# A vision tower on eight cores: probabilities turned in pairs of 64 queries, one block for the whole program, expert weights spread through DRAM

## The chip, the cores and the metric

One Trainium2 chip, eight NeuronCores, one launch. Each core runs the same program on its own inputs; nothing is exchanged between cores. The time is the device time of the slowest core in microseconds (us). In the profile PE is TensorE's matmul side, PEld its weight loads, DVE VectorE, ACT ScalarE, POOL GpSimd, SPq the queue of SyncE, from which every DMA of this kernel is issued.

## What is computed

A tower of four layers over 1024 tokens of 64 features for each of two batch items, in float32:

```
h = L0_tok(x)                              # patches, a DFT and a 64-wide embedding
h = h + L0_attn(layernorm(h))              # softmax(x W x^T / 8) x, 1024 x 1024
h = h + L0_ffn(layernorm(h))               # 16 experts, SwiGLU, hidden 128, top 2
h = h + L1_attn(layernorm(h))              # attention with a relative bias, then layernorm
h = h + L1_ffn(layernorm(h))               # 8 experts, gelu, top 2
h = h + L2_attn(layernorm(h))              # 4 encoder layers with linear attention, 8 heads
h = h + L2_ffn(layernorm(h))               # 6 experts of three matrices, top 2
h = h + L3_attn(layernorm(h))              # 8 heads, 64 features each
h = h + L3_ffn(layernorm(h))               # shared MLP + 4 experts, top 2
```

Four cores share a batch item. Each computes all 1024 tokens as far as the third layer and, from L3_attn on, only its own 256 queries.

## The kernel before

Tokens lie on partitions as `h[128, 8, 64]`: eight tiles of 128 tokens (NT = 8), in two halves of four (G = 2). `tw.xt[128, 512]` holds the normed tokens turned, features on partitions, even tiles in the rows 0 to 63 and odd tiles in 64 to 127, so that products with K = 64 go in pairs to the two row halves of TensorE. A float32 product is issued as two matmul instructions; a transpose is one. `ps` is PSUM with eight banks of 512.

**Stages and blocks.** Every stage opens a block of its own (`nc.Block()`): five instruction streams, one for each engine. At the end of a block all five engines, SyncE's queue too, wait for each other; then the next block's streams begin. There are seventeen blocks and sixteen joints between them: embed_stage; norm_stage and the stage behind it for seven of the branches; encoder_layers_stage, which norms for itself; store_stage. In the trace these joints are seen as an engine waiting for "PEq L503", "PEq L616", "PEq L254", "PEq L1646", "PEq L1759" or "PEq L2098". Within a block the order is by semaphores, with a counter for each (`Signal`, whose `passed` moves its base on when a stage is over).

**norm_stage** takes moments (L416), subtracts the mean (L439), takes the root on POOL (L432), scales (L470), turns the rows on TensorE (L569) and copies them to `xt`, the first half by ACT (L551), the second by DVE (L535). The first half of the moments has often been taken in the stage before (`following.begin`). TensorE fills the wait with products on a tile called idle (L236, `keep_warm`): three, three more after the first moments, three after the last. Where there is a Router, the experts' weights of each token are worked out by DVE (L1311 to L1389), turned by TensorE (L1240) and copied to `tw.ct` by DVE (L1393) and ACT (L1269).

**attention_stage** goes over units of 128 queries: 8 units in a0 (layer 0) and a1 (layer 1), 16 in a3 (layer 3). In step i TensorE makes the scores of unit i (S, L649: two products on the two row halves, 128x1024 scores over two of four banks), turns the probabilities of unit i-2 (T, L664: eight 128x128 transposes into the banks 4 and 5), and, from step 6 on, adds a quarter of a group's values (V, L682: four products on the two column halves). In the last steps only T and V, then only V are left. DVE takes the maximum (L758) and its negative (L761), ACT the exponential (L723). Bank 4 goes to `prob_t` by DVE (L771), bank 5 by ACT (L712); in a1, where DVE adds the bias to the scores (L748), ACT copies both (L710, L712). T of unit u waits for the exponential of u and, bank by bank, for the copies of u-1. V of a group waits for all copies of the group.

**swiglu_experts_stage** goes over the 16 experts of layer 0. The step of expert e on TensorE is: spread the weights of expert e+2 over the rows (L1672: one 128x512 product of the selector `sel128` with `tw.ct`, both rounded to fp32r with the rest in a second row), the first products of expert e+4 (L1442, two), the weighted products of expert e+1 (L1442 on `xs`, two), and the sum over hidden units of expert e (L1688, two). DVE multiplies the hidden units (L1724) and, from PSUM, tokens by spread weights (L1714). SyncE starts the loads of `mid`, `late` and `bias_strips` (L1656, L1657) when this stage's block begins.

Of the kernel before, what the change touches and what calls it, by code (L numbers as in the profile page):

```python
# [21 lines left out]
F32 = mybir.dt.float32  # L22
# [6 lines left out]
P = 128  # L29
# [4 lines left out]
D = 64  # L34
# [169 lines left out]
class Tower:  # L204
# [27 lines left out]

    def keep_warm(self, bank, products):

        for _ in range(products):
            self.nc.tensor.matmul(self.ps[:, bank, :], self.idle[:, 0:P], self.idle[:, :], start=True, stop=True)  # L236


def embed_stage(tw, x, wk, early, full, row):
# [14 lines left out]
    with ExitStack() as ctx:  # L254
# [7 lines left out]
        block = ctx.enter_context(nc.Block())  # L262
# [25 lines left out]
        def _(act):  # L288
# [7 lines left out]
            nc.scalar.copy(h[:, TPG:NT, :].rearrange("p t j -> p (t j)"), ps[:, TURN + 1, 0:TPG * D])  # L296
# [38 lines left out]
        def _(dve):  # L335
# [13 lines left out]
            nc.vector.tensor_copy(h[:, 0:TPG, :].rearrange("p t j -> p (t j)"), ps[:, TURN, 0:TPG * D])  # L349
# [14 lines left out]
class Norm:  # L364
# [116 lines left out]
    def rows(self, dve, x, b_first):  # L481

        for b in range(self.begun, self.halves):
            self.tile_moments(dve, x, b, b_first + b)
        for b in range(self.begun, self.halves):
            self.centre(dve, x, b, b_first + b)
# [6 lines left out]
def norm_stage(tw, src, affine=None, keep=None, router=None, load=None, norm=None, warm=3, own=False):  # L493
# [8 lines left out]
    IDLE = 1  # L502
    with ExitStack() as ctx:  # L503
# [6 lines left out]
        block = ctx.enter_context(nc.Block())  # L510
# [14 lines left out]
        def _(dve):  # L525
            norm.rows(dve, src, 0)
# [36 lines left out]
        def _(pe):  # L563
            norm.keep_warm(pe, IDLE, 0, warm, True)
            for i in range(H):

# [23 lines left out]
def attention_stage(tw, name, groups, QT, scale, query, keys, value, post, bias_strips, finish, out, beside=None,  # L590
# [25 lines left out]
    with ExitStack() as ctx:  # L616
# [10 lines left out]
        block = ctx.enter_context(nc.Block())  # L627
# [4 lines left out]

        @block.tensor
        def _(pe):
            opening.products(pe)
            for i in range(U + 2 * UG + 5):
# [16 lines left out]
                if 2 <= i < U + 2:  # L653
# [43 lines left out]
        def _(act):  # L697
            opening.copies_even(act)
            for i in range(U + 2 * UG + 5):
                opening.keep_even(act, i)  # L700
                if 2 <= i < U + 2:
# [6 lines left out]
                    if bias_strips is not None:  # L708

                        nc.scalar.copy(prob_t[:, g % 2, j, 0:4, nt * P:(nt + 1) * P],  # L710
                                       ps[:, T_BANK, :].rearrange("p (a b) -> p a b", a=4)).then_inc(pt_first.sem, 1)
                    nc.scalar.copy(prob_t[:, g % 2, j, 4:8, nt * P:(nt + 1) * P],  # L712
                                   ps[:, T_BANK + 1, :].rearrange("p (a b) -> p a b", a=4)).then_inc(pt_second.sem, 1)
# [20 lines left out]
        def _(dve):  # L734
            opening.copies_odd(dve)
            for i in range(U + 2 * UG + 5):
# [27 lines left out]
                if bias_strips is None and 2 <= i < U + 2:  # L764
# [4 lines left out]
                    if g >= 2 and u % UG == 0:  # L769
                        dve.wait_ge(o_ready.sem, o_ready(g - 1))  # L770
                    nc.vector.tensor_copy(prob_t[:, g % 2, j, 0:4, nt * P:(nt + 1) * P],  # L771
                                          ps[:, T_BANK, :].rearrange("p (a b) -> p a b", a=4)).then_inc(pt_first.sem, 1)
# [350 lines left out]
class Router:  # L1123
# [5 lines left out]
    def __init__(self, tw, experts, gate, bias, second_softmax, selectors, ups, next_func, hidden=None, own=False,  # L1129
# [7 lines left out]
            tw.counter(x) for x in ("rt_made", "rt_step", "rt_exp", "rt_turned", "rt_cleared"))  # L1137
        self.hidden_made, self.hidden_kept = tw.counter("rt_hidden_made"), tw.counter("rt_hidden_kept")
# [5 lines left out]
        self.LAST = 14 if second_softmax else 11  # L1144
# [5 lines left out]
    def place(self, ctx):  # L1150
# [18 lines left out]
        self.table = tw.sb("rt_table", [P, 1], ctx=ctx)  # L1169
# [61 lines left out]
    def turn(self, pe):  # L1231

        nc, tw = self.tw.nc, self.tw
        for g in range(self.halves):
# [8 lines left out]
    def exponentials(self, act):  # L1243
# [23 lines left out]
        for g in range(1, self.halves, 2):  # L1267
            act.wait_ge(self.turned.sem, self.turned(g + 1))
            nc.scalar.copy(tw.ct[:, self.w * g:self.w * g + self.w], tw.ps[:, self.TURN + g, 0:self.w])  # L1269
# [1639 lines left out]
```

## Time and profile before

| what | value |
|---|---|
| time, median of 3 runs | 394.85 us (392.68, 394.85, 415.85) |
| profiled execution | 394.68 us; span of its slowest core, core 6: 392.8 us |
| spans of the eight cores | 384.8 to 392.8 us |
| PE busy | 343.6 us, 87% of the span, 2101 matmuls |
| DVE, ACT, POOL busy | 208.5, 165.1, 53.5 us |
| DMA | 14.56 MB, nearly all ahead of 98 us |

The profile is of core 6. A matmul's row in a timeline has its start, then how long the burst lasted; the end of a matmul is modelled, with a tail behind the streaming, so bursts overlap in the list, and the cost of a burst is read from its start to the start of the next. TensorE's granted clock is 2.4 GHz in most of the span and 1.2 GHz in a few stretches; the page's clock row shows them in tenths of full speed, and its busy rows show PE at 8 or 9 tenths nearly everywhere outside the encoder (188 to 284 us):

```profile
PE   5878998999997999589788897998798889999985
...
PEclk9998999999999999899999688699999999999999
DMA  7992000891000000100000000000000000000000
```

### The profile page before, as it was taken

The page shows a single profiled execution, that of the slowest core. Times are in us where ns is not written, and L with a number is a line of the kernel's source. Part 1 is how long each engine was busy: PE and PEld are TensorE (multiplying, and loading weights), DVE is VectorE, ACT ScalarE, POOL GpSimd, SP SyncE. Part 2 cuts the span into 40 slices and gives each one's busy share as a digit, 9 for nine tenths or more (in the row PEclk, how much of TensorE's full clock was granted, in tenths as well). Part 3 has the DMA queues.
Part 4 walks back from the last instruction along what each step waited for, and adds up shares of the span by engine and source line. Part 5 has one row for each costly group of instructions (what it writes and reads, how often), then busy time and mean ns, then how long its engine had stood idle before and what let it go on. Part 6 is the DMA issues. An engine that isn't in the chain of part 4 may idle for free. (4 is left out here: it accounts for less than half of the span.)

```text
span 392.8 us, 5655 instructions; the slowest of 8 cores (384.8 to 392.8 us)
## 1 busy us (share of the span) xinstructions
PE 343.6 (87%) x2101; PEld 199.3 (51%) x2101; DVE 208.5 (53%) x602; ACT 165.1 (42%) x307; POOL 53.5 (14%) x77
## 2 busy tenths in 40 slices
PE   5878998999997999589788897998798889999985
PEld 4734554333324456444565665766554455555652
DVE  1056727655565852665654537447344368666242
ACT  1116716233311894150556554365553137555321
POOL 0020023000002020500522112222200110000120
PEclk9998999999999999899999688699999999999999
DMA  7992000891000000100000000000000000000000
GB/s 177 224 248 97 2 3 1 189 397 57 0 2 1 0 2 0 53 3 0 2 1 2 0 3 0 2 0 2 0 1 2 0 0 3 0 2 0 2 1 8
DMA packets 4391, 14.56 MB, mean 37 GB/s; under 512 B 910, under 2 KB 3342, under 8 KB 3852
## 3 DMA queue, kind: packets, MB, share of 16 engines
q1 hardware_dynamic: 4364, 14.20, 13.6%
q8 instruction: 17, 0.28, 0.3%
q14 instruction: 10, 0.08, 0.1%
HBM read 14.13 MB, written 0.07 MB: 36 GB/s over the span
## 5 line engine op out<-in xcount | busy, mean ns | idle before, releaser
L236 PE MATMUL ps<-idle 128*128 128x512 f32 x167 | 54.4, 454 | 12.0 <-PEq L616 5.3
L432 POOL TENSOR_TENSOR ln_rstd<-ln_widened,minus_half 128x4 f32<-128x4 f32 (+1 forms) x31 | 31.9, 1036 | 201.9 <-DVE ln_widened L425 201.9
L236 PEld LDWEIGHTS ps<-idle 128*128 128x128 f32 x167 | 32.4, 207 | 23.5 <-issue 13.8
L664 PEld LDWEIGHTS ps<-w_full,a_prob 128*128 128x128 f32 x256 | 28.2, 143 | 22.8 <-issue 11.9
L758 DVE TENSOR_REDUCE a_raw_max<-ps 128x1 f32<-128x1024 f32 x24 | 29.4, 1224 | 16.7 <-PE ps L649 16.3
L664 PE MATMUL ps<-w_full,a_prob 128*128 128x128 f32 x256 | 35.6, 283 | 1.0 <-ACT a_prob L723 0.3
L682 PE MATMUL ps<-a_prob_t,xn 128*64 128x256 f32 x256 | 32.9, 388 | 0.2 <-issue 0.2
L649 PE MATMUL ps<-xt,a_q 64*128 64x512 f32 x96 | 27.5, 654 | 3.1 <-ACT a_prob L723 3.0
L712 ACT COPY a_prob_t<-ps 128x512 f32<-128x512 f32 x32 | 18.9, 590 | 25.3 <-PE ps L664 25.3
L723 ACT ACTIVATE a_prob<-ps,a_nmax 128x1024 f32<-128x1024 f32 x24 | 26.9, 1120 | 4.7 <-DVE a_nmax L761 4.6
L1468 ACT ACTIVATE x_silus<-ps 128x1024 f32<-128x1024 f32 x16 | 16.1, 1022 | 30.0 <-PE ps L1442 30.0
L1724 DVE TENSOR_TENSOR x_hid<-x_silus,ps 128x1024 f32<-128x1024 f32 x16 | 19.5, 1221 | 16.4 <-PE ps L1442 15.1
L682 PEld LDWEIGHTS ps<-a_prob_t,xn 128*64 128x64 f32 x256 | 16.4, 136 | 9.9 <-issue 3.5
L771 DVE COPY a_prob_t<-ps 128x512 f32<-128x512 f32 x24 | 16.4, 683 | 4.3 <-PE ps L664 4.3
L1442 PE MATMUL ps<-xt,early 64*128 64x512 f32 x64 | 17.6, 636 | 0.5 <-ACT x_silus L1468 0.5
L1688 PE MATMUL ps<-x_hid,w_full 128*64 128x512 f32 x64 | 17.3, 618 | 0.4 <-DVE x_hid L1724 0.4
L1442 PE MATMUL ps<-x_xs,early 64*128 64x512 f32 x64 | 16.9, 605 | 0.0
L820 POOL TENSOR_TENSOR h<-h,a_y 128x128 f32<-128x128 f32 x12 | 5.5, 456 | 74.8 <-DVE a_y L801 74.3
L1856 DVE TENSOR_TENSOR xp_hid<-xp_a,ps 128x1024 f32<-128x1024 f32 x7 | 8.5, 1220 | 9.7 <-PE ps L1776 9.6
L1714 DVE TENSOR_TENSOR x_xs<-xt,ps 128x512 f32<-128x512 f32 x16 | 11.0, 687 | 4.0 <-PE ps L1672 3.7
L649 PEld LDWEIGHTS ps<-xt,a_q 64*128 64x128 f32 x96 | 7.6, 188 | 10.9 <-issue 5.4
L2243 ACT ACTIVATE xt<-ps,w_full 128x256 f32<-128x256 f32 x12 | 6.8, 564 | 14.2 <-PE ps L2338 13.8
(248 smaller groups left out, 553.1 us busy)
## 6 DMA issues: line engine op xcount, KB each, us to landing
bias_strips<-in_toeplitz SPq DMA_DIRECT2D x1, 4096.0 KB, 20.6
w_full<-in_full SPq DMA_DIRECT2D x1, 2109.0 KB, 23.0
early<-in_early SPq DMA_DIRECT2D x2, 1028.0 KB, 15.8
mid<-in_mid SPq DMA_DIRECT2D x2, 866.0 KB, 8.4
series<-in_x SPq DMA_DIRECT2D x4, 256.0 KB, 8.4
series<-in_x SPq DMA_DIRECT2D x2, 320.0 KB, 6.1
qk_rows<-in_qk SPq DMA_DIRECT2D x1, 512.0 KB, 4.6
series<-in_x SPq DMA_DIRECT2D x2, 192.0 KB, 8.5
```

Source lines behind the costliest of these rows:

```text
L236: self.nc.tensor.matmul(self.ps[:, bank, :], self.idle[:, 0:P], self.idle[:, :], start=True, stop=True)
L432: pool.tensor_tensor(self.rstd[:, t], self.widened[:, t], self.tw.minus_half[:, t], ALU.pow)\
L649: mm = nc.tensor.matmul(ps[:, S_BANK + 2 * (i % 2) + r, :], query(g, j, nt)[row], keys[row, :], start=True, stop=True)
L664: mm = nc.tensor.transpose(ps[:, T_BANK + half, k * P:(k + 1) * P], prob[:, u % 2, (4 * half + k) * P:(4 * half + k + 1) * P], tw.w("ident"))
L682: mm = nc.tensor.matmul(ps[64 * j:64 * j + 64, O_BANK + g % 2, 0:Q], value(members[j], 2 * (w % 4) + w // 4), prob_t[:, g % 2, j, w, :], s ...
L712: nc.scalar.copy(prob_t[:, g % 2, j, 4:8, nt * P:(nt + 1) * P], ps[:, T_BANK + 1, :].rearrange("p (a b) -> p a b", a=4)).then_inc(pt_secon ...
L723: nc.scalar.activation(prob[:, i % 2, :], source, ACT.Exp, bias=nmax[:, i:i + 1], scale=scale, accum_out=total[:, g, nt, j:j + 1]).then_in ...
L758: nc.vector.tensor_reduce(raw_max[:, i:i + 1], source, AX.X, ALU.max, negate=True)\
L771: nc.vector.tensor_copy(prob_t[:, g % 2, j, 0:4, nt * P:(nt + 1) * P], ps[:, T_BANK, :].rearrange("p (a b) -> p a b", a=4)).then_inc(pt_fi ...
L1442: mm = nc.tensor.matmul(tw.ps[:, bank + r, :], tw.early[row, first:first + H0], tokens[row, :], start=True, stop=True)
L1688: mm = nc.tensor.matmul(ps[D * r:D * r + D, Y, :], tw.w("l0_w3")[:, e * D:(e + 1) * D], hid[:, e % 2, r * BANK:(r + 1) * BANK], start=(e = ...
L1724: nc.vector.tensor_tensor(hid[:, e % 2, :], silus[:, e % ups.buffers, :], tw_banks(tw, ups.second_bank(e)), ALU.mult)\
```

## The change

**One block.** `tw.block` is opened once; every stage adds its streams to it, so that no joint is left. What the joints ordered is now ordered by waits on counters: DVE's moments wait for the tokens (`wait_rows`: `tokens_made`, `y_added`, `h_added`), TensorE's attention for the two copies of `xt` (`wait_turned`), the expert stages for the two copies of `ct` (`wait_weights`), the store for the last sum. In the norm stage behind the encoder the idle products go to bank 3 instead of 1, and TensorE's transposes wait for ACT's copy of `h`.

**Turning in pairs.** T is now sixteen transposes of 64 queries by 128 keys: for each of eight key tiles one on the row half 0 to 63 into bank 4 and one on 64 to 127 into bank 5. Both banks are complete only at the end, and T waits for both copies of the unit before at once. The copies have the same number of elements.

**Layer 0's weights.** `ct0` and `sel128` are plain float32, the Router for this stage drops its last two steps on DVE (L1384, L1389). The experts 0 to 2 (BY_PRODUCT = 3) are spread by a float32 product, which is two matmul instructions in place of one. For 3 to 15, SyncE writes `ct` (256 KB) to DRAM, waits for it, and reads each expert's two rows back, each repeated over 64 partitions (2 x 128 KB an expert, 26 DMAs); DVE then multiplies from SBUF. The loads of `mid`, `late` and `bias_strips` stand behind them in SyncE's queue.

```diff
+    def wait_turned(self, pe):
+        first, last = self.counter("ln_xt_copied"), self.counter("ln_xt_last")
+        pe.wait_ge(first.sem, first(0))
+        pe.wait_ge(last.sem, last(0))
+    def wait_weights(self, engine):
+        first, second = self.counter("rt_first_kept"), self.counter("rt_second_kept")
+        engine.wait_ge(first.sem, first(0))
+        engine.wait_ge(second.sem, second(0))
...
-        block = ctx.enter_context(nc.Block())
+        block = tw.block
...
-            norm.rows(dve, src, 0)
+            norm.rows(dve, src, 0, wait_rows)
...
-            norm.keep_warm(pe, IDLE, 0, warm, True)
+            norm.keep_warm(pe, idle, 0, warm, True)
             for i in range(H):
+                if left:
+                    pe.wait_ge(left.sem, left(i - 1))
...
-                    for half in range(2):
-                        if u >= 1:
-                            copied = pt_second if half else pt_first
-                            pe.wait_ge(copied.sem, copied(u))
-                        for k in range(4):
-                            mm = nc.tensor.transpose(ps[:, T_BANK + half, k * P:(k + 1) * P],
-                                                     prob[:, u % 2, (4 * half + k) * P:(4 * half + k + 1) * P],
-                                                     tw.w("ident"))
-                        mm.then_inc(p_turned.sem, 1)
+                    if u >= 1:
+                        pe.wait_ge(pt_first.sem, pt_first(u))
+                        pe.wait_ge(pt_second.sem, pt_second(u))
+                    for k in range(NT):
+                        for half in range(2):
+                            mm = nc.tensor.transpose(ps[:, T_BANK + half, k * D:(k + 1) * D],
+                                                     prob[rows_of(half), u % 2, k * P:(k + 1) * P], tw.w("ident")[rows_of(half), rows_of(half)])
+                            if k == NT - 1:
+                                mm.then_inc(p_turned.sem, 1)
...
-                    nc.scalar.copy(prob_t[:, g % 2, j, 4:8, nt * P:(nt + 1) * P],
-                                   ps[:, T_BANK + 1, :].rearrange("p (a b) -> p a b", a=4)).then_inc(pt_second.sem, 1)
+                    nc.scalar.copy(prob_t[:, g % 2, j, :, nt * P + D:(nt + 1) * P],
+                                   ps[:, T_BANK + 1, :].rearrange("p (a b) -> p a b", a=NT)).then_inc(pt_second.sem, 1)
...
+            tw.wait_weights(sp)
+            sp.dma_start(tw.spread_rows, tw.ct[:, :]).then_inc(weights_out, 16)
+            sp.wait_ge(weights_out, 16)
+            for e in range(BY_PRODUCT, E0):
+                for r in range(2):
+                    sp.dma_start(rows[D * r:D * r + D, e - BY_PRODUCT, :],
+                                 tw.spread_rows[D * r + e:D * r + e + 1, :].to_broadcast([D, BANK]))\
+                        .then_inc(spread_landed[e], 16)
...
-                if e + 2 < E0:
+                if e + 2 < BY_PRODUCT:
                     spread_over_rows(e + 2)
...
-                nc.vector.tensor_tensor(xs[:, e % 2, :], tw.xt[:, :], ps[:, SPREAD, :], ALU.mult).then_inc(scaled.sem, 1)
+                if e < BY_PRODUCT:
+                    dve.wait_ge(spread.sem, spread(e + 1))
+                    weights = ps[:, SPREAD, :]
+                else:
+                    dve.wait_ge(spread_landed[e], 32)
+                    weights = rows[:, e - BY_PRODUCT, :]
+                nc.vector.tensor_tensor(xs[:, e % 2, :], tw.xt[:, :], weights, ALU.mult).then_inc(scaled.sem, 1)
```

## Rows read from the trace of the kernel before

**Rows 1.** Spans and mean granted clock of the cores: the fastest and the slowest.
```profile
core 4: 384.8 us, clock 0.990
...
core 6: 392.8 us, clock 0.965
```

**Rows 2.** Timeline, PE, one step of a3: start us, us, engine, line, xcount.
```profile
341.29 1.13 PE L649 MATMUL ps<-xt,a_q 64*128 64x512 f32 x4
342.35 1.09 PE L664 MATMUL ps<-w_full,a_prob 128*128 128x128 f32 x8
343.37 1.08 PE L682 MATMUL ps<-a_prob_t,xn 128*64 128x256 f32 x8
344.38 1.13 PE L649 MATMUL ps<-xt,a_q 64*128 64x512 f32 x4
```

**Rows 3.** Timeline, PE, small matmuls: pairs on row halves, and a 64-row transpose.
```profile
320.53 0.68 PE L1086 MATMUL ps<-w_full 64*64 64x64 f32 x16
321.14 1.13 PE L649 MATMUL ps<-xt,a_q 64*128 64x512 f32 x4
...
194.96 0.46 PE L2384 MATMUL ps<-w_full,en_ek 64*128 64x64 f32 x4
...
199.40 1.12 PE L2445 MATMUL ps<-en_cw,en_qt 64*128 64x64 f32 x16
```

**Rows 4.** Timeline, DVE, maxima of two units apart in a3's first steps.
```profile
324.52 1.23 DVE L758 TENSOR_REDUCE a_raw_max<-ps 128x1 f32<-128x1024 f32 x1 [0.33 <-PE ps L649]
...
328.85 1.22 DVE L758 TENSOR_REDUCE a_raw_max<-ps 128x1 f32<-128x1024 f32 x1 [0.23 <-PE ps L649]
```

**Rows 5.** Timeline, ACT, exponentials of neighbouring units in a1.
```profile
142.25 1.19 ACT L723 ACTIVATE a_prob<-a_logits,a_nmax 128x1024 f32<-128x1024 f32 x1
...
144.34 1.20 ACT L723 ACTIVATE a_prob<-a_logits,a_nmax 128x1024 f32<-128x1024 f32 x1
```

**Rows 6.** Timeline, PE, one step of layer 0's experts.
```profile
74.32 0.50 PE L1672 MATMUL ps<-ct,sel 128*128 128x512 f32 x1
74.75 1.13 PE L1442 MATMUL ps<-xt,early 64*128 64x512 f32 x4
75.71 1.02 PE L1442 MATMUL ps<-x_xs,early 64*128 64x512 f32 x4
...
77.68 0.49 PE L1672 MATMUL ps<-ct,sel 128*128 128x512 f32 x1
```

**Rows 7.** Timeline, PE: two float32 products of 128x512.
```profile
290.96 1.96 PE L1552 MATMUL ps<-xp_a,w_full 128*128 128x512 f32 x4
```

**Rows 8.** SyncE: one issue from the timeline, one load to its landing from the DMA view.
```profile
71.38 0.60 SPq L1657 DMA_DIRECT2D bias_strips<-in_toeplitz  x1
...
qk_rows<-in_qk SPq DMA_DIRECT2D x1, 512.0 KB, 4.6
```

**Rows 9.** Timeline: a hand-over inside a block, then one across a joint.
```profile
61.40 0.37 ACT L551 COPY xt<-ps 128x256 f32<-128x256 f32 x1 [1.09 <-PE ps L569]
61.82 1.09 PE L1217 MATMUL ps<-early,xt 64*128 64x16 f32 x16
...
68.21 0.37 ACT L1269 CAST ct<-ps 128x256 fp32r<-128x256 f32 x1
68.87 0.47 PE L1672 MATMUL ps<-ct,sel 128*128 128x512 f32 x1 [1.04 <-PEq L503]
```

**Rows 10.** Timeline, DVE, joint behind layer 0's experts.
```profile
122.20 0.41 DVE L1736 TENSOR_TENSOR h<-h,ps 128x256 f32<-128x256 f32 x1
123.52 0.50 DVE L416 BATCH_NORM_STATS2 ln_moments<-h 128x6 f32<-128x128 f32 x2 [0.91 <-PEq L1646]
```

**Rows 11.** Timeline, PE, idle products and transposes behind the joints after a1 and the encoder.
```profile
163.50 3.49 PE L236 MATMUL ps<-idle 128*128 128x512 f32 x9 [4.30 <-PEq L616]
...
284.25 2.31 PE L236 MATMUL ps<-idle 128*128 128x512 f32 x9 [2.17 <-PEq L2098]
286.39 0.60 PE L569 MATMUL ps<-w_full,xn 128*128 128x128 f32 x4
```

More of the change, by code:

```diff
@@ L490, in passed, with norm_stage @@
             s.passed(halves)
-def norm_stage(tw, src, affine=None, keep=None, router=None, load=None, norm=None, warm=3, own=False):
+def norm_stage(tw, src, wait_rows, affine=None, keep=None, router=None, load=None, norm=None, warm=3, own=False, idle=1, left=None):
     nc = tw.nc
     turned, xt_copied, xt_last = tw.counter("ln_turned"), tw.counter("ln_xt_copied"), tw.counter("ln_xt_last")
-    IDLE = 1
     with ExitStack() as ctx:
@@ L509, in norm_stage @@
             router.place(ctx)
-        block = ctx.enter_context(nc.Block())
+        block = tw.block
         def pair_of(k):
@@ L626, in attention_stage, with rows_of @@
             logits = tw.sb(name + "_logits", [P, 2, N], ctx=ctx)
-        block = ctx.enter_context(nc.Block())
+        block = tw.block
         def parts(u):
             return u // UG, u % UG // QT, u % QT
+        def rows_of(half):
+            return slice(D * half, D * half + D)
         @block.tensor
         def _(pe):
+            tw.wait_turned(pe)
             opening.products(pe)
@@ L1378, in choose @@
             wait_step(b, hits + 2)
-            done(b, nc.vector.tensor_tensor(both[:, half(b)], c2[:, half(b), 0], c2[:, half(b), 1], ALU.add))
-        for b in range(self.halves):
+            if self.paired:
+                done(b, nc.vector.tensor_tensor(self.parts(b, 0)[0], self.by_pair(c2[:, half(b), 0]),
+                                                self.by_pair(c2[:, half(b), 1]), ALU.add))
+            else:
+                done(b, nc.vector.tensor_tensor(both[:, half(b)], c2[:, half(b), 0], c2[:, half(b), 1], ALU.add))
+        for b in range(0 if self.paired else self.halves):
             wait_step(b, hits + 3)
@@ L1384, in choose @@
             done(b, nc.vector.tensor_copy(high.bitcast(F32R), whole))
-        for b in range(self.halves):
+        for b in range(0 if self.paired else self.halves):
             wait_step(b, hits + 4)
@@ L1645, in swiglu_experts_stage @@
     IDLE = 2
+    weights_out = nc.alloc_semaphore("x0_weights_out")
+    spread_landed = {e: nc.alloc_semaphore(f"x0_landed{e}") for e in range(BY_PRODUCT, E0)}
     with ExitStack() as ctx:
+        rows = tw.sb("x0_rows", [P, E0 - BY_PRODUCT, BANK], ctx=ctx)
         hid = tw.sb("x0_hid", [P, 2, 2 * BANK], ctx=ctx)
         yt = tw.sb("x0_yt", [P, BANK], ctx=ctx)
-        block = ctx.enter_context(nc.Block())
+        block = tw.block
         @block.sync
         def _(sp):
+            tw.wait_weights(sp)
[6 more added lines that the diff above has]
+                        .then_inc(spread_landed[e], 16)
             for raw, src in later:
@@ L2298, in _ @@
                 act.wait_ge(following.centred.sem, following.centred(b + 1))
-                nc.scalar.copy(by_pair(h[:, tiles(b), :]), sums(2 * LAYERS - 1, b))
+                nc.scalar.copy(by_pair(h[:, tiles(b), :]), sums(2 * LAYERS - 1, b)).then_inc(h_kept.sem, 1)
         @block.gpsimd
@@ L2602, in vit_tower_kernel @@
         tw.bias_added = nc.alloc_semaphore("bias_added")
+        tw.tokens_made = [nc.alloc_semaphore(f"tokens_made{b}") for b in range(G)]
         tw.qk_landed = nc.alloc_semaphore("qk_landed")
         a3 = tw.sb("a3", [P, HEADS, P])
+        qk_rows = tw.sb("qk_rows", [P, 2, HEADS // 2, P])
+        tw.table = tw.sb("table", [P, 1])
         tw.xn = tw.sb("xn", [P, NT, D])
@@ L2730, in store_stage, with _ @@
 def store_stage(tw, h, out):
-    with tw.nc.Block() as block:
-        @block.sync
-        def _(sp):
-            sp.dma_start(out.rearrange("(p k) j -> p (k j)", k=NTO), h[:, 0:NTO, :].rearrange("p k j -> p (k j)"))\
-                .then_inc(tw.out_landed, 16)
-            sp.wait_ge(tw.out_landed, 16)
+    block = tw.block
+    @block.sync
+    def _(sp):
+        added = tw.counter("x_yadded")
+        sp.wait_ge(added.sem, added(0))
+        sp.dma_start(out.rearrange("(p k) j -> p (k j)", k=NTO), h[:, 0:NTO, :].rearrange("p k j -> p (k j)"))\
+            .then_inc(tw.out_landed, 16)
+        sp.wait_ge(tw.out_landed, 16)
 def twice(a):
```

101 lines of the change are left out of this document (64 added, 37 removed).

## The prediction

> **What bounds the kernel now.** I read the cores first. The slowest, core 6, takes 392.8 us at a mean clock of 0.965, the fastest 384.8 at 0.990 [rows 1]. A core at 1.2 GHz for a share x of its span has a mean of 1 - x/2, so core 6 spent 27.5 us there (2 x 0.035 x 392.8), core 4 7.7 us. The 19.8 us more cost 8.0 us, 0.4 us each. One stretch of some 10 us more or less on the slowest core moves the time by 4 us; I keep core 6 as it is and put this into the range. My sum is made against the profiled execution: span 392.8, time 394.7, 1.9 us around it. The runs' median is 394.85.
>
> Then the timeline of TensorE by stage, with the gaps' releasers. Outside the encoder, which the change leaves alone but for its two ends, it works burst after burst. In a3 a full step goes scores, transposes, values, scores: 1.06 + 1.02 + 1.01 = 3.09 us, without a gap [rows 2]. In a3's first steps, still without values, VectorE decides: its maxima lie 4.33 us apart for two units with 0.56 us of waiting between them [rows 4]. In a1 ScalarE has 2.09 us of work a unit back to back, an exponential and both copies [rows 5]. In layer 0's experts TensorE is full again, 3.36 us a step, of which the spread takes 0.43 (74.32 to 74.75) [rows 6]. The rest is joints, where all engines stand for 0.3 to 1 us [rows 9, 10].
>
> **The change, part by part.**
>
> *Transposes.* The trace has no pair of 64-row transposes. The exact form on one half only is L2384: four in 0.46 us, of which about 0.22 is the last one's tail, so 0.06 to 0.08 us each [rows 3]. What a pair on both halves costs is seen with small products: sixteen 64x64 (L1086), in pairs, take 0.61 us from their start to the next burst's (320.53 to 321.14), the entry and exit of the tiling in it; sixteen L2445, also in pairs and with 128 columns of float32 weights each, last 1.12 us less a tail of some 0.2, so 0.9 to 1.0 [rows 3]. The first is nearest, as its cadence is that of L2384; I take 0.61 for a T burst, bounds 0.61 and 1.0, against 1.02 now. A second gain: scores and transposes now stand in one tiling. Next to a burst of another tiling the two products of a score burst take 1.06 us [rows 2], and the same form next to its own kind 0.96 (L1442, 74.75 to 75.71) [rows 6]. A full step becomes 0.96 + 0.61 + 1.01 = 2.58 us, 0.51 less, with the upper bound for T 0.12 less.
>
> a3 has nine steps with scores and values behind the first one: 9 x 0.51 = 4.6. The first such step gains 0.4 and the last two, without scores, 0.35 each. The four before it fall from 2.17 to at best 1.9 + 0.2 of hand-over, as VectorE decides; their gain, some 0.3, is half lost again where T now waits for both copies. Sum for a3 5.8. VectorE with 4.33 - 0.56 = 3.77 us for two units, and ScalarE with its 1.9, stay below 2 x 2.58, so TensorE goes on deciding. a0 has only four steps with values; in its last two T waits for VectorE's copy, which comes behind a maximum that starts with the scores' end, so it gains 1.3 and not 2. In a1 ScalarE's 2.09 and the wait of T for both of its copies (until now the second bank's copy ran beside the first four transposes) leave 0.8. Together 7.9 us; with the upper bound for T 2.
>
> A rule speaks against this. The Trainium skill (TensorE: Matmul & The Clock Gate, section on the 56 ns gap) says that with hardware decode off the sequencer spends about 62 ns on each matmul, which binds once the array work is shorter. By it sixteen transposes take 0.99 us, nothing is won, and the sum would end near 380. This trace does not agree: sixteen L1086 took 0.61 us, 38 ns each [rows 3].
>
> *Layer 0's experts.* Thirteen spreads go: 13 x 0.43 = 5.6 us [rows 6]. Three stay and become float32: two such products lasted 1.96 us (L1552), 0.98 each [rows 7], 0.55 more than now, 1.65 in all. Net 3.9. A step is then 2.93 us; VectorE has 1.22 + 0.69 in it and does not decide. The two steps saved on VectorE in the Router gain nothing, because ScalarE's activations end at 68.2 and only then copies its half of `ct` [rows 9]. The cover of the new DMAs: `ct` is there at 68.6 (68.21 + 0.37). 512 KB landed 4.6 us after its issue [rows 8], so 256 KB should be out by 71 to 73.3 and the first pair back by 73.5 to 77.5. Expert 3's rows are used behind VectorE's work for expert 1, near 76.5: by three float32 spreads, first products and two weighted ones after 68.6. So it is just covered, at worst 1 us late, once. After that SyncE issues a pair in 2 x 0.60 us [rows 8] and 2.93 are needed. The loads of `mid`, `late` and `bias_strips` move behind 26 issues, 16 us; they ended near 98 of the span and are used from 127 on. The wait of SyncE for the write holds only these.
>
> *Joints.* Inside a block a consumer starts 0.05 us behind a copy's end (61.77 to 61.82), across a joint 0.29 (68.58 to 68.87) [rows 9]. There are twelve of this kind, 0.28 to 0.63 each, 4.25 in all; less 12 x 0.05, 3.6 us go. At three joints, behind experts of the layers 0, 1 and 2, the next instruction is VectorE's own, and it stood 0.91 us (122.61 to 123.52) [rows 10]: 2.7 less 0.15, 2.5 us. Behind the encoder, TensorE was free at 282.1 but began its nine idle products at 284.25, and the transposes queued behind them until 286.39 [rows 11]. Now the nine start at once and end near 284.4, and the rows are ready about then, as the root ends at 283.9: 1.9 us. Behind a1, the nine idle products were issued after a gap of 4.30 us, ran at 1.2 GHz (3.49 us against 2.31) and held the transposes [rows 11]; six now run ahead in the gap, so 0.8 more. Joints together 8.8 us. Bounds: 4.5, if each joint gives back half (idle products issued at the wrong place, other waits in their stead), and 10.
>
> *Sum.* 7.9 + 3.9 + 8.8 = 20.6 us. Span 372.2, time 374.1 us.
>
> **The rivals.**
>
> *Transposes gain nothing* (a pair doesn't overlap, or each half waits for its 128 columns of weights as L2445 does): T stays 1.0, attention gives 2 instead of 7.9, 380 us. For it: no row has such a pair, and L2445's cadence [rows 3]. Against it: L2384 alone is already twice as quick as that. 13%.
>
> *Joints give back half*: 4.3 us less, 378.4. For it: the idle products are queued ahead of transposes, and what now starts earlier may stand behind them. 10%.
>
> *Clock*: the slowest core gets a stretch at 1.2 GHz more (378) or less (370); TensorE has less to do in the attentions, and the stages come earlier. It spreads the forecast rather than replacing it; 12% beyond it.
>
> *Slower: rows out of DRAM come late.* Place: VectorE's wait for expert e's rows, behind which its own multiplication of hidden units stands, and TensorE behind that. If a pair came only every x us, thirteen steps would take 13 (x - 2.93) more. From x = 4.5 all is lost, at 5.2 the time is 374.1 + 29.5 = 403.6. Against it: 512 KB came in 4.6 us with its latency [rows 8], a pair is 256 KB, and pairs are queued without waits. 2%.
>
> **How the numbers follow.** All three parts as worked out: 60%, 374, itself 371 to 377. The rest of 3% is for what I don't see. The range 369 to 381 takes in half of the clock's case and both smaller gains. About 2% is what a measurement of this kernel can tell from no change, so faster means below 387: the forecast and the first three rivals are, 95%. Within 2% needs late rows of 4 to 5 us: 3%. Slower 2%.
>
> **What the profile after would show.** In a3 the step from scores to scores at 2.5 to 2.6 us, sixteen transposes in 0.5 to 0.6; 1.0 there means the first rival. An expert's step at 2.93, no wait of VectorE on a DMA. No waits for "PEq L503" or the like; VectorE's L416 behind L1736 after 0.05 us. The span from the encoder's last sums to L569 shorter by 2 us. I am wrong if VectorE or ScalarE gaps grow in the attentions, if a wait on `rows` shows, or if PE's clock is lower in the attentions.

## The result and the profile after

The changed kernel takes 373.62 us in the median of four runs (372.6 to 378.07), the kernel before beside it 393.76: a ratio of 0.953, 95% interval 0.942 to 0.964, so it is faster by 20.1 us. Forecast were 374.1 us and a range of 369 to 381. The profiled execution took 373.82 us, the span of its slowest core 371.8.

The cores view of the changed kernel, as [rows 1], with its fastest and slowest core:

```profile
core 1: 371.8 us, clock 0.963
...
core 6: 364.8 us, clock 0.984
```

By 2 x (1 - clock) x span core 1 spent 27.5 us at 1.2 GHz, as much as core 6 of the kernel before, so the gain isn't one of the clock. Where no core is named, the lines below are of a run's slowest core. Timeline of PE, one step of a3; the scores are now L669, the transposes L684, the values L702:

```profile
320.02 1.13 PE L669 MATMUL ps<-xt,a_q 64*128 64x512 f32 x4
320.98 0.66 PE L684 MATMUL ps<-w_full,a_prob 64*128 64x64 f32 x16
321.57 1.08 PE L702 MATMUL ps<-a_prob_t,xn 128*64 128x256 f32 x8
322.58 1.13 PE L669 MATMUL ps<-xt,a_q 64*128 64x512 f32 x4
```

Against [rows 2] scores fell from 1.06 to 0.96 us, transposes from 1.02 to 0.59, and the step from 3.09 to 2.56. Timeline of PE, layer 0's experts with the last float32 spread (L1718) and one full step:

```profile
67.78 1.12 PE L1718 MATMUL ps<-ct,sel 128*128 128x512 f32 x2
68.83 1.13 PE L1476 MATMUL ps<-x_xs,early 64*128 64x512 f32 x4
...
70.90 1.13 PE L1476 MATMUL ps<-xt,early 64*128 64x512 f32 x4
71.86 1.02 PE L1476 MATMUL ps<-x_xs,early 64*128 64x512 f32 x4
72.82 1.08 PE L1735 MATMUL ps<-x_hid,w_full 128*64 128x512 f32 x4
73.83 1.13 PE L1476 MATMUL ps<-xt,early 64*128 64x512 f32 x4
```

The step is 2.93 us, against 3.36 in [rows 6]; a float32 spread costs 1.05. Timelines of SyncE and of VectorE in the same stage: the write, the first reads, and the first multiplication from SBUF:

```profile
63.52 0.33 SPq L1693 DMA_DIRECT2D spread_rows<-ct  x1
67.34 4.20 SPq L1697 DMA_DIRECT2D x_rows<-spread_rows  x7
...
72.70 0.69 DVE L1767 TENSOR_TENSOR x_xs<-xt,x_rows 128x512 f32<-128x512 f32 x1 [1.40 <-DMA x_rows<-spread_rows]
```

VectorE waits 1.40 us for expert 3's rows, TensorE does not: it wants them weighted at 74.79, and they are ready at 73.39. Timeline of PE behind the encoder: first the two rows of the kernel before that stand on either side of those in [rows 11], the last sums (L2478) and the products behind the transposes (L1201):

```profile
281.47 0.61 PE L2478 MATMUL ps<-w_full,en_yt 128*128 128x128 f32 x4
...
287.23 1.13 PE L1201 MATMUL ps<-xt,mid 64*128 64x256 f32 x8 [0.24 <-ACT xt L551]
```

And the changed kernel, with the last sums, the nine idle products, the transposes and the same products (L1222):

```profile
270.45 0.61 PE L2535 MATMUL ps<-w_full,en_yt 128*128 128x128 f32 x4
270.81 2.32 PE L248 MATMUL ps<-idle 128*128 128x512 f32 x9
272.97 0.38 PE L585 MATMUL ps<-w_full,xn 128*128 128x128 f32 x2
...
274.35 1.13 PE L1222 MATMUL ps<-xt,mid 64*128 64x256 f32 x8 [0.39 <-ACT xt L565]
```

From the last sums to the transposes there are 2.52 us where there were 4.92, and no joint is in them. To the products behind them there are 3.90 us where there were 5.76, 1.9 less.

**How kernels are compared here.** In most executions of `e1_old_turns` to `e8_two_products`, and of the kernel before beside them, the cores of one die or both had a lower clock over most of the span (medians of 386 to 399 us, against 412 to 413), so medians differ for reasons outside the kernels. I therefore fit a line through the spans of all cores of all runs of a kernel against their mean clock (the comparable cores, those over 0.945), and read it at 0.970; this is what "at equal clock" means below. Every core runs the same program, so this uses 24 to 56 spans a kernel, with a standard error of 0.1 to 0.2 us. For the kernel before it gives 390.9, 390.5 and 390.4 us in three sets of runs, for the changed kernel 369.1 and, run again, 369.2. So 21.3 us are gained at equal clock; the 20.1 us of the medians differ from it by less than their interval.

The second measure is the time of a stage, on each core from one anchor of TensorE to the next, less 0.4 us for each us at 1.2 GHz in it; the table has the medians over the cores, each kernel's own sum of stages below. The 0.4 is a mean and does not fit every stage: from a1's end to the Router's scores the changed kernel takes 9.2 us on each core, whether 6.8 or 10.2 us at 1.2 GHz begin there, so what the columns differ by in that row is mostly the correction. The sum of the changed kernel profiled again is 360.3. Sums are therefore good to about 1 us, a3 and layer 0's experts alone to about 0.1, the other stages to some 0.4.

| stage, us at 2.4 GHz | before | after | old turns | blocks | products | sequence |
|---|---|---|---|---|---|---|
| start to a0's first scores | 26.2 | 25.3 | 25.5 | 26.5 | 25.1 | 25.9 |
| a0, to its last output products | 28.3 | 26.5 | 28.2 | 26.1 | 26.5 | 27.6 |
| to the first spread of weights | 12.2 | 11.7 | 11.7 | 12.4 | 11.7 | 11.7 |
| layer 0's experts, to a1's scores | 61.0 | 56.2 | 56.2 | 57.6 | 60.3 | 56.2 |
| a1 | 27.3 | 26.6 | 27.3 | 26.6 | 26.6 | 28.0 |
| behind a1, to the Router's scores | 9.4 | 8.6 | 8.1 | 9.5 | 8.7 | 8.1 |
| layer 1's experts and the encoder | 111.1 | 107.7 | 107.2 | 111.3 | 107.1 | 107.1 |
| behind the encoder, to a3's scores | 33.1 | 32.4 | 32.4 | 33.4 | 32.4 | 32.4 |
| a3 | 53.9 | 47.6 | 53.9 | 47.6 | 47.6 | 51.3 |
| from a3 to the end | 19.3 | 18.3 | 18.7 | 18.9 | 18.2 | 18.4 |
| sum | 381.7 | 360.8 | 369.2 | 369.7 | 364.2 | 366.7 |

### The profile page after: what moved, and what is told of

The parts are those of the page before. It is cut to its first block, busy times and chain, and to the rows that moved or that the text cites. A ratio compares the mean times of both kernels' runs of the same rounds, so it can differ in the third digit from the quotient of the medians.

```text
span 371.8 us, 6008 instructions; the slowest of 8 cores (364.8 to 371.8 us)
## 1 busy us (share of the span) xinstructions
PE 324.9 (87%) x2347; PEld 189.2 (51%) x2347; DVE 206.2 (55%) x598; ACT 166.4 (45%) x307; POOL 52.0 (14%) x77
## 4 chain that ended last, share of the span: by engine, by line
PE 64%; DVE 17%; ACT 7%; POOL 6%; issue 3%; DMA 1%; DVEq 0%; POOLq 0%
PE ps L1476 8%; PE ps L702 7%; POOL ln_rstd L446 6%; PE ps L669 5%; PE ps L1735 4%; PE ps L248 4%; DVE a_raw_max L778 4%; PE ps L684 3%; DVE ln_moments L430 2%; PE ps L2517 2%; PE ps L2525 2%; PE ps L335 2%; PE ps L1845 2%; ACT a_prob L743 2%; PE ps L1569 2%
## 5 line engine op out<-in xcount | busy, mean ns | idle before, releaser
L248 PE MATMUL ps<-idle 128*128 128x512 f32 x167 | 51.5, 439 | 4.3 <-DVE ln_moments L430 3.2
L248 PEld LDWEIGHTS ps<-idle 128*128 128x128 f32 x167 | 31.4, 200 | 14.3 <-DVE ln_moments L430 5.9
L702 PE MATMUL ps<-a_prob_t,xn 128*64 128x256 f32 x256 | 32.9, 388 | 0.2 <-issue 0.2
L684 PEld LDWEIGHTS ps<-w_full,a_prob 64*128 64x128 f32 x512 | 20.2, 138 | 24.8 <-issue 22.9
L669 PE MATMUL ps<-xt,a_q 64*128 64x512 f32 x96 | 26.8, 637 | 3.2 <-ACT a_prob L743 3.0
L684 PE MATMUL ps<-w_full,a_prob 64*128 64x64 f32 x512 | 22.1, 225 | 6.2 <-DVE a_prob_t L791 3.1
L732 ACT COPY a_prob_t<-ps 128x512 f32<-128x512 f32 x32 | 18.9, 592 | 9.9 <-PE ps L684 9.8
L702 PEld LDWEIGHTS ps<-a_prob_t,xn 128*64 128x64 f32 x256 | 16.3, 136 | 8.1 <-ACT a_prob_t L730 0.6
L430 DVE BATCH_NORM_STATS2 ln_moments<-ps 128x6 f32<-128x128 f32 x32 | 7.9, 288 | 8.6 <-PE ps L2535 4.3
L669 PEld LDWEIGHTS ps<-xt,a_q 64*128 64x128 f32 x96 | 7.4, 185 | 9.7 <-ACT a_prob L743 4.8
## 6 DMA issues: line engine op xcount, KB each, us to landing
bias_strips<-in_toeplitz SPq DMA_DIRECT2D x1, 4096.0 KB, 24.3
```

The costliest lines, as they stand in the source:

```text
L669: mm = nc.tensor.matmul(ps[:, S_BANK + 2 * (i % 2) + r, :], query(g, j, nt)[row], keys[row, :], start=True, stop=True)
L684: mm = nc.tensor.transpose(ps[:, T_BANK + half, k * D:(k + 1) * D], prob[rows_of(half), u % 2, k * P:(k + 1) * P], tw.w("ident")[rows_of(h ...
L702: mm = nc.tensor.matmul(ps[64 * j:64 * j + 64, O_BANK + g % 2, 0:Q], value(members[j], 2 * (w % 4) + w // 4), prob_t[:, g % 2, j, w, :], s ...
L732: nc.scalar.copy(prob_t[:, g % 2, j, :, nt * P + D:(nt + 1) * P], ps[:, T_BANK + 1, :].rearrange("p (a b) -> p a b", a=NT)).then_inc(pt_se ...
```

## The experiments

The first four undo one part each, from the changed kernel.

**Old transposes** (`e1_old_turns`): the removed lines of the transposes and of their copies come back, the rest stays.

```diff
-                    for k in range(NT):
-                        for half in range(2):
...
+                    for half in range(2):
+                        if u >= 1:
+                            copied = pt_second if half else pt_first
+                            pe.wait_ge(copied.sem, copied(u))
+                        for k in range(4):
...
+                                                     prob[:, u % 2, (4 * half + k) * P:(4 * half + k + 1) * P],
```

> The changed kernel with the transposes, their waits and their copies as before: eight 128x128 a unit; one block and the spread through DRAM stay. Theory, from the two traces' stages (a3 53.5 to 47.2 us, a0 29.4 to 26.0, a1 26.8 to 26.2): the transposes are worth 10.3 us, so 384, with a T burst of 1.0 us and a step of 3.1 in a3, scores beside them again 1.06. First rival, the size I had predicted: 7.9 us, so 381.5. Second rival: part of those 10.3 us belongs to the single block (a0's opening, a3's opening come earlier), and the loss is 6 or less, 379.

378.6 us at equal clock, 9.4 more (lowest time 382.98). By stage a3 loses 6.3 us, a0 1.8, a1 0.7: 8.8 together. The 10.3 us that I had read from the two traces were too much by a0, where core 6 of the kernel before had 3.4 us at 1.2 GHz and core 1 of the changed one had none. Timeline of PE with the old form on core 2: the transposes cost 1.02 to 1.03 us, the scores beside them 1.06 again:

```profile
327.33 1.13 PE L669 MATMUL ps<-xt,a_q 64*128 64x512 f32 x4
328.39 1.09 PE L684 MATMUL ps<-w_full,a_prob 128*128 128x128 f32 x8
329.42 1.08 PE L702 MATMUL ps<-a_prob_t,xn 128*64 128x256 f32 x8
330.43 1.13 PE L669 MATMUL ps<-xt,a_q 64*128 64x512 f32 x4
```

**Blocks** (`e2_blocks`): in each stage

```diff
-        block = tw.block
+        block = ctx.enter_context(nc.Block())
```

> The changed kernel with a block for each stage again, all its new waits kept; transposes and DRAM spread stay. Theory: the joints come back, 5.9 us by the stages that the two traces show (8.8 predicted, the 0.8 behind a1 and some more given back to a lower clock there), so 379 to 380. Rival 1, the predicted size: 382.4. Rival 2: the joints' time was cover for waits that would have come anyway, loss under 2 us, 375. The stretch at 1.2 GHz behind a1 should be 3.4 us again if the single block is what makes it longer, and stay 6.8 to 10.2 if the faster attention does.

378.3 us at equal clock, 9.1 more; the predicted 8.8 stands, and the 5.9 in the expectation, read from two traces of different clock, does not. The largest piece, 3.6 to 4 us, lies in layer 1's experts and the encoder with its two ends; layer 0's experts have 1.4, a1's end 1, the start 1. The stretch at 1.2 GHz behind a1 is 3.4 us again on four of the six comparable cores, 6.8 and 13.7 on the other two.

**Products for all experts** (`e3_products16`), rounded to fp32r as in the kernel before, with the Router's two steps back:

```diff
-BY_PRODUCT = 3
+BY_PRODUCT = 16
...
-            sp.dma_start(tw.spread_rows, tw.ct[:, :]).then_inc(weights_out, 16)
-            sp.wait_ge(weights_out, 16)
...
-            tw.ct = tw.sb("ct0", [P, BANK], ctx=l0)
+            tw.ct = tw.sb("ct0", [P, BANK], F32R, ctx=l0)
```

> The changed kernel with all 16 experts' weights spread by a product of fp32r as before, and the Router's two steps back; no DRAM rows; one block and pairs stay. Theory: TensorE's step in layer 0's experts is 3.36 us again and 13 x 0.43 - 3 x 0.6 = 3.8 us are lost, so 377.4. Rival: what the DRAM way saves it partly loses by its waits and its DMA traffic beside TensorE's work, loss 2 us or less, 375.5. Second rival: the loads of the later weights come earlier again and help somewhere, no loss.

373.6 us at equal clock, 4.4 more; the stage itself grows from 56.2 to 60.3, by 4.1. The rival of hidden waits and contention is out: nothing of the 3.9 predicted is given back. The stage ahead, with the Router's two steps in it, stays at 11.7 us, as predicted. Timeline of PE on core 3, the step with its product (L1711), 3.35 us again:

```profile
73.01 0.49 PE L1711 MATMUL ps<-ct,sel 128*128 128x512 f32 x1
73.43 1.13 PE L1472 MATMUL ps<-xt,early 64*128 64x512 f32 x4
74.39 1.02 PE L1472 MATMUL ps<-x_xs,early 64*128 64x512 f32 x4
75.35 1.08 PE L1728 MATMUL ps<-x_hid,w_full 128*64 128x512 f32 x4
76.36 0.50 PE L1711 MATMUL ps<-ct,sel 128*128 128x512 f32 x1
```

The three undone parts sum to 9.4 + 9.1 + 4.4 = 22.9 us at equal clock, against 21.3 for all, and by the sums of the table to 8.4 + 8.9 + 3.4 = 20.7, against 20.9. So they add up within what the two measures can tell; whether they overlap by 1 to 2 us or not at all stays open.

**Same transposes, one half after the other** (`e4_sequence`):

```diff
-                    for k in range(NT):
-                        for half in range(2):
+                    for half in range(2):
+                        for k in range(NT):
```

> The changed kernel with the sixteen transposes of a unit in another order: eight on the row half 0 to 63, then eight on 64 to 127; the same sizes, waits and copies. Theory: what makes the burst short is that neighbours in the queue work on the two halves at once; in sequence each takes 0.06 to 0.08 us as L2384 did, T 1.0 to 1.2 us, and in a3 (13 steps) and a0 the time grows by 0.4 to 0.6 a step: 381 to 383. Rival: the shorter rows alone make it quick, each transpose is 0.04 us whatever its neighbour: 373.6, T still 0.6.

The times themselves settle nothing (1.007 of the kernel before, interval 0.984 to 1.031). At equal clock it has 375.6 us, 6.4 more, where 7.4 to 9.4 were expected: order alone is some two thirds of what the transposes gain. By stage a3 loses 3.7 us, a1 1.4 and a0 1.1; in a1 (28.0 us) the sequence is worse than the old form (27.3). Timeline of PE on core 2:

```profile
326.92 0.95 PE L684 MATMUL ps<-w_full,a_prob 64*128 64x64 f32 x16
327.81 1.08 PE L702 MATMUL ps<-a_prob_t,xn 128*64 128x256 f32 x8
328.82 1.13 PE L669 MATMUL ps<-xt,a_q 64*128 64x512 f32 x4
329.79 0.96 PE L684 MATMUL ps<-w_full,a_prob 64*128 64x64 f32 x16
```

In sequence the sixteen take 0.89 us, 56 ns each; in pairs 0.59, 37 ns each. So of the 0.53 us that a full step of a3 gains, 0.30 come from the order, 0.13 from the smaller form (1.02 to 0.89) and 0.10 from the scores, which are quicker whatever the order. That they are so because they now stand beside a burst of their own tiling is a reading from [rows 2] and [rows 6], where the same form takes 1.06 and 0.96; no run tests it alone. The Trainium skill (TensorE: Matmul & The Clock Gate, section "The mechanism" of the part on row/col tiling) says that a weight load overlaps products in flight only where its row group differs. This pair of runs agrees: the same instructions in another order cost half as much again. The order changes one thing more, though: in pairs neighbours write the banks 4 and 5 in turn, in sequence eight write one bank. No run separates the two. L1086 [rows 3] speaks for the row halves: its products change halves (of columns too) from one to the next, all write one bank, and they have the quick cadence of 38 ns.

**The changed kernel again** (`e5_as_after`), no edit.

> The changed kernel itself, once more beside the kernel before, as the ground to which the other runs are compared: 0.953 of the kernel before. If the chip of these runs gives the stage table of the first trace (a3 47.6 us, layer 0's experts 56.2 from the first spread to the next attention's scores), differences of 1 us between kernels can be read stage by stage.

369.2 us at equal clock, lowest time 371.96, a3 47.6 and layer 0's experts 56.2: the ground holds.

**The gap behind a1 filled** (`e6_fill_a1`):

```diff
-                            lambda pool: (scale_encoder_weights(tw, pool), branch.beside(pool)), branch, norm_r1, warm=8,
+                            lambda pool: (scale_encoder_weights(tw, pool), branch.beside(pool)), branch, norm_r1, warm=20,
```

> The changed kernel with 20 idle products behind attention a1 instead of 8, so that TensorE's gap of 3.2 us there (149.9 to 153.0) is filled up to the transposes. Theory: that gap is what the clock fell after; the stretch at 1.2 GHz behind a1 (6.8 to 10.2 us on every core) goes or becomes short, 0.4 us for each of its us: 2.5 to 4 us less, 370 to 371. Rival 1: the clock falls at its own times whatever this gap holds, or falls later in the encoder instead: 373.6. Rival 2: the idle products hold back the transposes behind them: 374 or more.

369.7 us at equal clock: no gain, and no loss on the transposes. The windows view of core 4, the stretch behind a1 and then the encoder, of the changed kernel first (PE, PEld, DVE, ACT and POOL busy; PEclk; DMA share; GB/s):

```profile
150.00:170.00 20.00, 15.35 (x68) 7.42 (x67) 12.57 (x63) 5.54 (x8) 4.78 (x6) 0.83 0.00 0
178.00:270.00 92.00, 81.58 (x592) 59.45 (x593) 50.69 (x169) 50.42 (x109) 22.41 (x29) 0.93 0.00 1
```

And the same core and windows with the gap filled:

```profile
150.00:170.00 20.00, 17.68 (x88) 9.14 (x88) 13.96 (x65) 5.33 (x8) 4.78 (x6) 1.00 0.00 0
178.00:270.00 92.00, 81.30 (x593) 59.07 (x593) 50.99 (x169) 51.44 (x110) 22.51 (x30) 0.93 0.00 1
```

Behind a1 the clock is 1.00 instead of 0.83 here (three of the four comparable cores have no stretch there any more, the fourth 6.8 us). But the share at 1.2 GHz in the whole span did not fall: over the 34 comparable cores of all six executions it is 20.2 us, standard error 1.4, against 19.3 (0.9) over the 56 of the changed kernel. The stretch was also cheap where it lay: the time from a1's end to the Router's scores is 8.92 us on these four cores, against 9.18 with the stretch. Filling one gap took away its own stretch and bought nothing in the sum, which speaks for the first rival. Whether stretches elsewhere came by the filling stays open.

**DRAM rows delayed** (`e7_write_twice`):

```diff
             sp.wait_ge(weights_out, 16)
+            sp.dma_start(tw.spread_rows, tw.ct[:, :]).then_inc(weights_out, 16)
+            sp.wait_ge(weights_out, 32)
```

> The changed kernel with the expert weights written to DRAM twice, one write after the other, before the rows are read back; so the first rows come some 3.8 us later (one write, issued at 63.5, was out by 67.3). Theory: TensorE wants expert 3's weighted tokens at 74.8 and VectorE took its rows at 72.7 for 0.7 us, so there are 1.4 us of slack; 2.4 us are lost once, and none later, as a pair of rows then comes every 1.2 us: 376. Rival 1: later experts wait as well, 4 us or more lost. Rival 2: the rows were really far ahead of their use, 0.

369.7 us at equal clock, 0.5 more, where 2.4 were expected. By stage the cores lose between nothing and 1.6 us, 0.45 on average; TensorE waits on three of the eight (0.39, 0.73 and 1.23 us). Timelines of core 2, which lost most: SyncE, then VectorE, then PE:

```profile
68.07 0.32 SPq L1695 DMA_DIRECT2D spread_rows<-ct  x1
70.26 11.96 SPq L1699 DMA_DIRECT2D x_rows<-spread_rows  x19
...
75.86 0.69 DVE L1769 TENSOR_TENSOR x_xs<-xt,x_rows 128x512 f32<-128x512 f32 x1 [4.14 <-DMA x_rows<-spread_rows]
...
76.61 1.13 PE L1476 MATMUL ps<-x_xs,early 64*128 64x512 f32 x4 [1.23 <-DVE x_xs L1769]
```

The second write took 2.2 us, not 3.8, so the delay was smaller than the expectation had it, and the arrival varies by core (in the changed kernel VectorE waits 0 to 2.7 us for the first rows). What stands of the theory is its form: where TensorE waits, it waits once, at expert 3, and then has 2.93 us between experts against some 1.2 us between pairs of rows.

**Only two products** (`e8_two_products`):

```diff
-BY_PRODUCT = 3
+BY_PRODUCT = 2
```

The last two experts here share one counter for the landing of their rows.

> The changed kernel with the weights of only the first two experts spread by products, so that expert 2's rows come through DRAM too. Theory: one float32 spread of 1.06 us goes, but expert 2's weighted products would start at 70.8 and its rows are there at 72.7 at the earliest plus 0.7 us of VectorE: 2.6 us of waiting for 1.06 saved, 375. Rival: the rows come in time, 372.5.

370.6 us at equal clock, 1.4 more; the stage grows by 0.9 in the median. Timelines of core 1, VectorE and PE, with the wait that the third product had covered:

```profile
72.88 0.69 DVE L1768 TENSOR_TENSOR x_xs<-xt,x_rows 128x512 f32<-128x512 f32 x1 [3.64 <-DMA x_rows<-spread_rows]
...
73.63 1.13 PE L1476 MATMUL ps<-x_xs,early 64*128 64x512 f32 x4 [2.19 <-DVE x_xs L1768]
```

So two products are too few, and the cover is thin. On core 1 TensorE stands for 2.19 us, on the five other comparable cores for 0.3 to 1.4. It also stands 0.54 us for VectorE's product of hidden units (L1778, at 69.30), which the third spread had covered. No run has four.

**Pairs alone** (`e9_pairs_only`): the kernel before with nothing but the change of the transposes and their copies.

> The kernel before with the pairs of transposes alone: a block a stage, all experts' weights spread by products. Theory: the pairs are worth the same with and without the rest, 8.8 us by the stages (a3 6.3, a0 1.8, a1 0.6), so 385 where the kernel before has 394. Rival 1: they need the single block to pay (openings of the attentions), 5 us or less, 389. Rival 2: they make part of the longer stretch at 1.2 GHz behind a1 (3.4 us in the kernel before, 6.8 to 10.2 with one block and either form of the transposes): then that stretch grows here too.

386.78 us against 394.6, ratio 0.978 (0.973 to 0.984), so faster, though the interval leaves open whether by 2%; at equal clock 381.1 against 390.4, 9.3 less. a3 47.6, a0 26.2, a1 26.6: the same three stages as in the changed kernel to 0.3 us. The pairs need nothing of the rest. The stretch at 1.2 GHz behind a1 is 3.4 us on five cores and 13.7 on three (in the kernel before 3.4 on six and 6.8 on two); with one block it is 6.8 or 10.2 on all eight, with the old transposes (`e1_old_turns`) too, and with the blocks back (`e2_blocks`) it is 3.4 on four of six. So the single block makes it regular and mostly longer; that the pairs have a part in the 13.7 is not excluded.

**One joint, behind the encoder** (`e10_one_joint`):

```diff
+                first_block.__exit__(None, None, None)
+                tw.block = ctx.enter_context(nc.Block())
```

> The changed kernel in two blocks, with a single joint behind the encoder. Theory: this joint alone is worth 2.4 us (from the last sums to the transposes 4.9 us with it, 2.5 without), 376, and the stretch at 1.2 GHz behind a1 stays long, since that joint is not there. Rival 1, the 1.9 us that I had predicted. Rival 2: the joint only moves the wait of the transposes for the root, under 1 us.

376.51 us in the median, 370.9 at equal clock: 1.7 more, and 2.0 by the stages on both sides of the joint. Timeline of PE, where the nine idle products (eight of them in the list) are late again:

```profile
270.26 0.61 PE L2535 MATMUL ps<-w_full,en_yt 128*128 128x128 f32 x4
273.04 3.27 PE L248 MATMUL ps<-idle 128*128 128x512 f32 x8 [2.18 <-PEq L2761]
```

It is nearer the predicted 1.9 than the 2.4 of the expectation, which counted only to the transposes: the products behind them gain 1.9, as the rows from the two traces show. On four of the eight cores a stretch of 3.4 us at 1.2 GHz begins with these late products, between 269.7 and 273.6; none begins there on any core of the changed kernel.

**A copy of a1 moved to VectorE** (`e11_share_copies`), for odd units:

```diff
-                    if bias_strips is not None:
+                    if bias_strips is not None and u % 2 == 0:
...
-                if bias_strips is None and 2 <= i < U + 2:
+                if 2 <= i < U + 2 and (bias_strips is None or i % 2):
```

> The changed kernel with the first bank of every other unit of a1 copied by VectorE instead of ScalarE. Theory: in a1 ScalarE sets the pace, 2.09 us a unit of which a copy is 0.47; with one copy less in two units it has 1.86 and VectorE 1.4 + 0.33 of 2.09, so a1 gets 0.8 to 1.5 us shorter, 372.5. Rival: VectorE's copy stands behind its own pass over the scores of a later unit and ends no sooner than ScalarE's second copy did, so nothing is won, or 0.5 us lost.

a1 falls from 26.6 to 25.8 us. At equal clock the kernel has 367.5, 1.7 less; the time is 372.45 us in the median, ratio to the kernel before 0.943 (0.938 to 0.949), which overlaps that of the changed kernel. So a1's gain of 0.85 us is sure, the rest of the 1.7 isn't. Timeline of PE on core 1: the scores of two units now lie 3.72 us apart (126.68 to 130.40), against 4.20 (126.63 to 130.83) on core 1 of the changed kernel:

```profile
126.68 1.11 PE L669 MATMUL ps<-a_k,a_q 64*128 64x512 f32 x4
127.90 0.72 PE L684 MATMUL ps<-w_full,a_prob 64*128 64x64 f32 x16
...
129.88 0.71 PE L684 MATMUL ps<-w_full,a_prob 64*128 64x64 f32 x16 [0.35 <-ACT a_prob_t L732]
130.40 1.11 PE L669 MATMUL ps<-a_k,a_q 64*128 64x512 f32 x4
```

## Why the prediction held, and where its steps were off

**Transposes: 7.9 predicted, 8.8 measured.** A burst of T taken at 0.61 us was 0.59; scores at 0.96 were 0.96; the step of 2.58 was 2.56. The choice between the two nearest rows, L1086's cadence and L2445's [rows 3], decided this: the upper bound would have made it 2 us. The rival that transposes gain nothing falls with 37 ns each. The 62 ns a matmul, which the prediction quotes from the Trainium skill (TensorE: Matmul & The Clock Gate, the section on the 56 ns gap), did not bind here either. Why L2445, a product and no transpose but of the same form (64*128 64x64), takes 0.9 to 1.0 us for sixteen stays open. The terms that were mis-sized: a3 5.8, measured 6.3; a0 1.3, measured 1.8. In a3 it is the four steps before the first values. Timeline of PE, the scores at their start and end, first of the kernel before:

```profile
323.34 1.13 PE L649 MATMUL ps<-xt,a_q 64*128 64x512 f32 x4 [1.07 <-ACT a_prob L723]
...
332.00 1.13 PE L649 MATMUL ps<-xt,a_q 64*128 64x512 f32 x4
```

And of the changed kernel:

```profile
309.27 1.13 PE L669 MATMUL ps<-xt,a_q 64*128 64x512 f32 x4 [1.07 <-ACT a_prob L743]
...
317.04 1.13 PE L669 MATMUL ps<-xt,a_q 64*128 64x512 f32 x4
```

The four fell from 8.66 to 7.77 us, 0.9, where I had left 0.15 of it, although T now does wait for VectorE's copy in them, 0.2 to 0.5 us each. The first full step, on the other hand, gained 0.1 and not 0.4 (3.10 to 2.98). Where in a0 the 0.5 came from stays open. In a1 0.8 was taken and 0.7 came; T waits there for ScalarE's second copy, up to 0.65 us a unit, and `e11_share_copies`, which takes work from ScalarE, shows that ScalarE set the pace.

**Layer 0's experts: 3.9 predicted, 4.1 to 4.4 measured.** The step of 2.93 is exact. A float32 spread cost 1.05 and not the 0.98 of [rows 7]. What missed is the sign "no wait of VectorE on a DMA": there is one, 1.40 us on core 1, and by the prediction's own list ("if a wait on `rows` shows") that was a sign of being wrong. My range for the first pair, 4.9 to 8.9 us behind `ct`, was short too: it came 9.2 us behind the issue of the write (63.52 to 72.70). The need had been read off VectorE's queue, which was free 7.8 us behind the write's issue, close to the 7.9 predicted; but TensorE asks for the product only at 74.79, 11.3 us behind it. That is why the wait cost nothing; "just covered" is borne out by `e8_two_products`, where it isn't. The later loads are issued 14.6 us later, where 16 were predicted: `bias_strips` at 85.95 instead of 71.38. It landed 24.3 us behind its issue, at 110.3 instead of 92.0, and is read first at 120.9.

**Joints: 8.8 predicted, 9.1 measured.** Behind the encoder 1.9 predicted, 1.7 to 2.0 by `e10_one_joint`. From layer 0's last sum on VectorE (L1789, 111.77 for 0.42 us) to its next moments (L430, 112.22) there are 0.03 us now, against 0.91 in [rows 10]. The rival that half is given back, through idle products or waits put in their place, falls with `e2_blocks`.

**Clock.** I kept the slowest core's 27.5 us at 1.2 GHz without a reason beyond its being so before, and the slowest core has as much; that step was luck as much as insight. Over all comparable cores the share did not change: 18.8 us, standard error 0.5, in the 160 of the kernel before and 19.3 (0.9) in the 56 of the changed one. Only its place did: behind a1 it went from 4 to 8 us in the mean (by the stretches that begin at 151 to 164 us), while in a0 a stretch of 3.4 us stood on all eight cores of the kernel before and stands on two of the changed one, four in its second profile. The prediction's clock rival, a stretch more or less on the slowest core, stays what a single run can show: the four times of the changed kernel spread over 5.5 us.

**The sum.** 20.6 us predicted, 20.1 gained in time, 21.3 at equal clock and 20.9 by the stages. Undone singly, the three parts come to 8.8, 9.1 and 4.1 in the stages or fits above, so each was priced a little low (by 0.9, 0.3 and 0.2 us). Inside the terms misses cancelled, as in a3, where the opening steps gave more and the first full step less. So the mechanism is borne out part by part, and the nearness of the total, 0.5 us, is better than its terms deserve and than what the measures can tell.

## What to carry to other kernels

Where a burst of small products sets a pace, give neighbours in the queue different row halves, and look whether the bursts around it can stand in the same tiling: here order alone was worth 0.3 us of a burst of 0.9, and the scores beside it became 0.1 us quicker. A wait that a faster engine shows is not yet a loss; ask when the engine behind it wants the result. When two traces are compared stage by stage, take the stretches of lower clock out first: they made a0's gain 3.4 us instead of 1.8. And do not read a change of the clock from one trace of each kernel, as its stretches differ from run to run.

## What the runs showed that I had not expected

Order decides more than the smaller form: with the halves in sequence, a1 is slower than with the old transposes. A second write of the same 256 KB let SyncE go on after 2.2 us (68.07 to 70.26), the first one of the changed kernel after 3.8 (63.52 to 67.34). Being first is not the reason, as with the blocks back (`e2_blocks`) the only write takes 2.0 to 2.3 us on all comparable cores; the reason stays open. The single block, which takes waiting away, left longer stretches at 1.2 GHz behind a1 than the joints had. And idle products in TensorE's 3.2 us gap behind a1 removed the stretch at 1.2 GHz there on three cores of four, while the whole kernel's share at 1.2 GHz did not fall.
